# Expert tiles with Relu: the second bias leaves TensorE and is added by VectorE as it copies the tile out of PSUM

### What does this kernel compute?

```python
def _L1_ffn_ref(x, w_router, b_router, w1, b1, w2, b2):
    B, S, D, E = (4, 256, 128, 8)
    H = 2 * D
    scores = jax.nn.softmax(x @ w_router + b_router, axis=2)
    expert_probs = jnp.max(scores, axis=2)
    expert_idx = jnp.argmax(scores, axis=2)
    h = jax.nn.relu(jnp.einsum('bsd,edh->ebsh', x, w1) + b1[:, None, None, :])
    y = jnp.einsum('ebsh,ehd->ebsd', h, w2) + b2[:, None, None, :]
    onehot = jax.nn.one_hot(expert_idx, E, dtype=x.dtype)
    out = jnp.einsum('ebsd,bse->bsd', y, onehot)
    return out * expert_probs[..., None]
...
x = x + 0.5 * _L0_ffn_ref(_layernorm(x), ...)   # Gelu mixture, two experts a token
x = x + _L0_attn_ref(_layernorm(x), ...)
x = x + 0.5 * _L0_ffn_ref(_layernorm(x), ...)
x = x + 0.5 * _L1_ffn_ref(_layernorm(x), ...)   # Relu mixture
x = x + _L1_attn_ref(_layernorm(x), ...)        # a scan
x = x + 0.5 * _L1_ffn_ref(_layernorm(x), ...)   # Relu mixture
```

### Which lines change?

The bias `b2` of all experts (8 x 128 values) is loaded to all 128 partitions instead of one. TensorE's product of the row of ones is gone, and the first product with `dn1` starts the bank. VectorE loads the tile's expert into a register of its own and, in place of the copy, adds the expert's 128 columns of `b2f` to the bank. The row of ones and its memset are gone.

```diff
@@ -186,7 +186,6 @@
         b2f = carve(E * D).rearrange("p (e d) -> p e d", e=E)
-        one_row = carve(P)
@@ -520,7 +519,8 @@
             def relu_weights(which):
                 for dst, name in which:
-                    sp.dma_start(dst, t_in[name]).then_inc(relu_weights_in, 16)
+                    of = t_in[name].partition_broadcast(P) if name == "b2" else t_in[name]
+                    sp.dma_start(dst, of).then_inc(relu_weights_in, 16)
@@ -531,7 +531,7 @@
             sp.wait_ge(RT["up_done"], relus[0]["tile"])
-            relu_weights(((b2f[0:1], "b2"),))
+            relu_weights(((b2f, "b2"),))
@@ -698,10 +698,9 @@
                     to = ps[:, 4, 0:P]
-                    e.matmul(to, one_row[0:1], b2f[0:1, bass.ds(ex, 1), :].rearrange("p e d -> p (e d)"), start=True, stop=False)
                     for c in range(nf):
                         mm = e.matmul(to, hT1[:, n % 2, c, :],
-                                      dn1[:, bass.ds(ex, 1), c, :].rearrange("p e d -> p (e d)"), start=False, stop=(c == nf - 1))
+                                      dn1[:, bass.ds(ex, 1), c, :].rearrange("p e d -> p (e d)"), start=(c == 0), stop=(c == nf - 1))
@@ -1655,8 +1654,6 @@
-                else:
-                    e.memset(one_row[0:1], 1.0)
@@ -1674,11 +1671,17 @@
                 def rows_out(b, s, n):
+                    if kind == 1:
+                        if s == 0:
+                            e.wait_ge(RT["slots_ready"], st["half"] + b + 1)
+                            e.wait_ge(relu_weights_in, 48 * (relus.index(st) + 1))
+                        ex = e.value_load(expert_of[0:1, b, s:s + 1], min_val=0, max_val=E - 1)
                     e.wait_ge(RT["y_done"], n + 1)
                     if kind == 0:
                         ins = e.tensor_reduce(yt[:, b, s, :], ps[:, 4, 0:2 * D].rearrange("p (a d) -> p d a", a=2), AX.X, ALU.add)
                     else:
-                        ins = e.tensor_copy(yt[:, b, s, :], ps[:, 4, 0:P])
+                        ins = e.tensor_tensor(yt[:, b, s, :], ps[:, 4, 0:P],
+                                              b2f[:, bass.ds(ex, 1), :].rearrange("p e d -> p (e d)"), ALU.add)
                     ins.then_inc(RT["y_copied"], 1)
```

### What does the profiler show before the change?

One profiled execution on the slowest core, in us unless ns is written; L12 is line 12 of the kernel. 1 busy time (PEld: TensorE's weight loads), 2 busy tenths in 40 slices (PEclk: granted clock), 3 DMA queues, 4 the chain that ended last, 5 costly groups with the idle time before them and its releaser, 6 DMA issues.

```text
span 1440.5 us, 29122 instructions
## 1 busy us (share of the span) xinstructions
PE 1029.0 (71%) x10254; PEld 713.8 (50%) x10292; DVE 835.9 (58%) x1946; ACT 654.0 (45%) x1326; POOL 554.9 (39%) x514
## 2 busy tenths in 40 slices
PE   1289942589989899726997564924778888887594
PEld 1277841234444444315876443612556666665463
DVE  4354634877777787253545342337468887885432
ACT  2255530236766666723555231216646565651241
POOL 3432214852111120060440526025258787872242
PEclk9999975669999999957998775556669887875697
DMA  7413120000000000021320211011411111101132
GB/s 223 126 36 88 38 90 25 1 1 1 2 1 0 0 1 1 1 80 50 102 58 16 79 48 43 25 24 56 124 44 36 36 36 37 39 19 60 43 94 63
DMA packets 86198, 66.40 MB, mean 46 GB/s; under 512 B 23211, under 2 KB 78259, under 8 KB 85173
## 3 DMA queue, kind: packets, MB, share of 16 engines
q1 hardware_dynamic: 79925, 52.07, 12.1%
q0 software_dynamic: 6144, 12.60, 3.0%
HBM read 39.15 MB, written 25.48 MB: 45 GB/s over the span
## 4 chain that ended last, share of the span: by engine, by line
PE 50%; DVE 16%; issue 16%; ACT 9%; POOL 4%; DMA 3%; SPq 2%; DVEq 0%; POOLq 0%; ACTq 0%
PE ps L672 5%; PE ps L696 5%; PE ps L772 5%; PE ps L809 4%; PE ps L921 4%; PE ps L685 3%; PE ps L792 3%; DVE maxima L1736 3%; PE ps L893 3%; PE ps L703 2%; PE ps L675 2%; DVE arena L1807 2%; ACT arena L1227 2%; DVE xn L1576 2%; PE ps L628 2%
## 5 line engine op out<-in xcount | busy, mean ns | idle before, releaser
L1491 POOL TENSOR_TENSOR arena<-arena 128x512 f32<-128x512 f32 x126 | 214.8, 1725 | 94.4 <-ACT arena L1227 37.9
L1736 DVE TENSOR_REDUCE maxima<-ps 128x1 f32<-128x512 f32 (+3 forms) x320 | 191.7, 634 | 59.5 <-PE ps L775 39.6
L1227 ACT ACTIVATE arena<-ps 128x512 f32<-128x512 f32 x256 | 143.2, 596 | 115.2 <-PE ps L893 110.2
L1181 ACT ACTIVATE arena<-ps 128x1024 f32<-128x1024 f32 (+1 forms) x192 | 150.4, 812 | 72.7 <-PE ps L792 37.5
L1499 POOL DMA_INDIRECT xs_rows<-xn,slot_of x96 | 93.1, 970 | 228.4 <-DVE slot_of L1627 192.3
L1506 POOL DMA_INDIRECT arena<-ys_rows,slot_of x96 | 91.2, 950 | 222.1 <-DMA ys_rows<-arena 195.0
L1807 DVE TENSOR_TENSOR arena<-arena,ps 128x1024 f32<-128x1024 f32 x189 | 154.8, 857 | 24.4 <-PE ps L906 23.9
L772 PE MATMUL ps<-arena 128*128 128x512 bf16 (+3 forms) x362 | 117.0, 350 | 11.4 <-DVE maxima L1736 6.1
L1668 DVE TENSOR_TENSOR hT<-ps,hT 128x512 fp32r<-128x512 f32 x92 | 63.6, 691 | 95.5 <-ACT hT L1125 95.5
L696 PE MATMUL ps<-wdn,hT 128*128 x736 | 114.3, 299 | 5.2 <-DVE arena L1679 5.0
L661 PE MATMUL ps<-ident,arena 128*128 128x128 f32 x152 | 48.4, 319 | 85.4 <-issue 37.2
(11 more groups left out here) (215 smaller groups left out, 1986.7 us busy)
## 6 DMA issues: line engine op xcount, KB each, us to landing
arena<-xs_rows SPq DMA_DIRECT2D x12, 512.0 KB, 5.1
arena<-dn_dram SPq DMA_DIRECT2D x16, 256.0 KB, 3.7
ys_rows<-arena SPq DMA_DIRECT2D x8, 512.0 KB, 2.9
ys_rows<-arena SPq DMA_DIRECT2D x12, 320.0 KB, 2.4
xs_rows<-arena SPq DMA_DIRECT2D x2, 1472.0 KB, 9.1
arena<-xs_rows SPq DMA_DIRECT2D x8, 320.0 KB, 3.3
arena<-up_dram SPq DMA_DIRECT2D x8, 256.0 KB, 5.5
arena<-up_dram SPq DMA_DIRECT2D x2, 1024.0 KB
```

The lines of the kernel that those rows point to most:

```text
L1181: e.activation(probT[:, m % 2, 2 * pair:2 * pair + 2, 0:w], ps[:, 2 + 2 * pair:4 + 2 * pair, 0:w], ACT.Exp, scale=SCALE).then_inc(AT["exp_ ...
L1227: e.activation(to, ps[:, 4 + n % 2, :].rearrange("p (d m t) -> p t m d", d=DBK, t=TU), ACT.Exp, scale=-1.0).then_inc(SC["decay_ready"], 1)
L1491: e.tensor_tensor(hsf[t % 3][:, cols], decayf[u % 2][:, t4 * W + cols.start:t4 * W + cols.stop], hsf[(t - 1) % 3][:, cols], ALU.mult).then ...
L1736: e.tensor_reduce(maxf[:, at_max[0]:at_max[-1] + 1:max(1, at_max[-1] - at_max[0])], ps[:, n % 2, 0:ng * w].rearrange("p (g k) -> p g k", g ...
```

### How fast was the old version?

| | |
|---|---|
| median of 3 runs | 1480.34 us (1472.65 to 1480.38) |
| the profiled execution, its own time | 1442.34 us |
| its span, mean granted TensorE clock | 1440.5 us, 0.819 of full speed |
| TensorE busy with matmuls | 1029.0 us (71%) |
| VectorE busy | 835.9 us (58%) |
| ScalarE busy | 654.0 us (45%) |
| GpSimd busy | 554.9 us (39%) |

### What was expected?

It took TensorE to bound the kernel where the change acts. Savings of 6.2, 9.4, 5 and 6.2 us, summing to 26.8, less 2 us for tails, gave about 25 us off 1480.34: 1455 us, range 1445 to 1467.

### What happened to the run time?

The edit saved 2.8% of the run time.

The changed kernel takes 1408.54 us (median of 10 runs, 1399.74 to 1411.44), the kernel before 1471.61 us in the same series (10 runs, 1437.47 to 1482.81). The ratio is 0.9721, 95% interval 0.9667 to 0.9774; it leaves out the slower runs of either kernel, and as the kernel before scatters by 45 us and the changed one by 12, the medians lie further apart (63 us, 4.3%) than the ratio says.

What follows compares the result with a forecast made beforehand.

Steps and rivals of the forecast that it cites:

- The direction: Whole kernel: faster by over 0.5%, given a chance of 0.89.
- the removed term: Relu tiles: TensorE's bias product leaves the chain of waits, 0.41 us a tile at full clock, 0.72 us at half clock.
- twelve products of 0.72 us and one of 0.78: First Relu stage, second half: bias products on the chain at half clock, whose removal was to save 9.4 us.
- The same error stood in the base: Whole kernel: the time before the change, 1480.34 us, from which the net gain of about 25 us was taken.
- the sum: Relu halves of both stages: savings of 26.8 us in all, before 2 us set against them.
- 15 tiles of 0.41 us: First Relu stage, first half: bias products removed at full clock, 6.2 us saved.
- 5 and 6.2 us: Last stage, first and second half: savings expected from removing the bias product.
- 1.2 us off the last stage's first half: Last stage: TensorE would wait for the second half's rows, so 5 us counted in place of 6.2.
- the register load and the add hide in the loop: VectorE in the Relu tiles: its added work fits in idle time, 0.69 us before a copy of 0.29 us.
- the tails: Ends of the four Relu halves: longer evictions, each tile waiting for the one before, cost 2 us.
- The rival named for a slower end: Relu tiles: register load stalls VectorE over a microsecond each, VectorE sets the pace, 1495 us; slower by over 0.5%: 0.03.

### Why was the prediction wrong?

The main cause. The bias product spanned one row of TensorE's 128, between products that span all. With it in the loop, TensorE's granted clock stayed at half (0.50, 1.2 GHz) through a whole half of the Relu tiles in 9 of the 16 halves that were traced; with the product gone or spread over 128 rows, in none of 16. In the second half of the first stage it stayed down in every trace with the low product, and otherwise rose to full (2.4 GHz) within its first 8 us. The proof needs nothing taken off TensorE: with the product kept, but spread over 128 rows of 1/128, the kernel took 1408.22 us, the same as with the product removed (1408.54 us), while the kernel before took 1455.73 us in that series. With the one-row product put back into the changed kernel it took 1454.06 us, ratio to before 0.9985. In four traces of kernels whose product spans 1 or 32 rows, at least the second half of the first Relu stage ran at 0.50 each time and took 55.0 to 55.5 us; in the four others it reached full clock and took 32.0 to 35.9 us.

Point by point:

- The direction and the removed term were right, the size was not. The prediction had 25 us and a range down to 1445 us; measured were 1408.54 us, 63 us under the median of before in its series and 2.8% by the ratio.
- The step that failed: it priced the second half of the first Relu stage by the half clock in the trace, twelve products of 0.72 us and one of 0.78, 9.4 us. That took the clock of the trace as a given of the place. The half became 22.1 us shorter (55.0 to 32.9 us), because the clock itself hung on the product: in the kernel before TensorE was busy 28.00 of 28.00 us from 900 to 928 us and the clock stayed at 0.50.
- The same error stood in the base. The one trace of before, an execution of 1442 us, had only one of its halves at half clock, while its timed runs had a median of 1480 us. The prediction took the sum from the trace and subtracted it from the median, and did not ask what the 38 us between them were. A second trace of the same kernel (1468.5 us of span) shows them: two further halves at half clock, 53.4 us in place of 33.6 and a last stage of 90.0 us in place of 70.6. Those are gains of the change too, and none of them was in the sum. The timed runs of the kernel before bear this out: of 13, the shortest (1430.09 us) had a mean clock of 0.833 and the longest (1479.33 us) one of 0.797.
- The work itself was worth less than forecast, an error the other way. For the first half of the first stage the sum had 15 tiles of 0.41 us, 6.2 us; at full clock in both traces but for the first tiles, it became 4.7 us shorter. For the last stage, nearly all at full clock in both traces, it had 5 and 6.2 us; up to the first tile of the second half 2.8 us were gained, and from there on 0.2. Three things took the rest. A tile came every 1.5 to 1.7 us in place of 1.8 to 2.0, a gain near 0.3 us and not 0.41; the traces do not show why it is not the whole. They show only that TensorE's weight loader, waiting for no other engine, stood idle for 9.8 us in 30 tiles ahead of the product with `up1` against 2.8 us before, while 7.3 us ahead of the bias product's load went. In the first half, TensorE waited behind the routing work on VectorE: two tiles started 3.68 us apart there, 2.86 us before. And in the second half the gather of the first half's rows did not become faster: VectorE waited 4.87 us for it in the loop (1.4 us before), and TensorE's tiles behind it.
- The prediction took 1.2 us off the last stage's first half because TensorE might have to wait for the second half's rows. It did not wait: they are fetched at 1347.38 us and TensorE begins on them at 1350.21 us, right behind the first half's last products.
- VectorE's side was judged nearly rightly. The prediction let the register load and the add hide in the loop and set 2 us aside for the tails. The add with a column block picked by register takes 0.29 us like the copy. With the bias left out and no register loaded, the kernel took 1404.09 us, so the new work costs 4.5 us by the medians, whose ranges overlap, and 2.6 us by the traces.
- The rival named for a slower end, a register load that stalls VectorE for more than a microsecond a tile, did not occur: the load takes 0.30 us (median of 60), and 0.19 us of register arithmetic follow it.

What it is about the product that counts: with the product over 128 rows, and zeros in all but row 0 of its operand of ones, the kernel took 1413.56 us, ratio 0.98, and with all rows at 1/128 it took 1408.22 us, so neither the number of nonzero products nor TensorE's work in columns holds the clock down. With 32 rows it took 1454.92 us, as before. So it is the height of the instruction, at least among neighbours of 128 rows: heights between 32 and 128, and a loop of low products alone, were not run. The Trainium skill, "TensorEngine Tiling (Array Packing)", section "Key Properties", says that changing the tiling mode drains the engine, and its section "Available Configurations" lists 32 rows as a mode of its own. No trace shows in which mode a product is issued. The durations fit as far as they reach: a product of 1 or 32 rows takes 0.41 us from its weight load to the next one's, of 128 rows 0.22 us, and the weight loader stands idle 0.17 us ahead of the low one. That one such product a tile can also keep the clock from rising is measured; by what path it does so, through a switch or otherwise, is open. So is why some halves escape it: in the four traces with a low product, the first half of the first stage reached full clock in two, the first half of the last stage in one, and the second half of the last stage in all four.

The Trainium skill, "TensorE: Matmul & The Clock Gate", section "What's actually happening", has the clock throttled by default and released by activity. Here matmuls filled 43.25 of 44 us at a clock of 0.50, so busy time as a profile shows it was not enough, and the measurement decides.

### What carries over to other kernels?

A matmul of few rows among matmuls of 128 is not cheap because it is small: pad it to 128 rows (weights of 1/128, or zeros beside row 0, with the other operand in all 128 partitions) or take it off TensorE, and look at the granted clock of the stretch before and after. When a loop keeps TensorE busy and the clock stays at 0.50, ask what in the loop holds it there before you price anything by that clock. And when the timed runs scatter by per cents and the trace sits at their fast end, find what differs in a second trace first: here the scatter was the effect.

### What was not expected of the hardware?

- One low product a tile (0.41 us of about 1.9) can hold the clock at 0.50 for some 50 us at a time, and so it lengthens the half: 53.4 us against 33.6 us for the same instructions of the kernel before.
- Its removal steadied the time as well: runs from 1399.74 to 1411.44 us after the change (one more execution took 1417.28), 1437.47 to 1482.81 us before it.
- At full clock, a one-row weight load is hardly shorter than one of 128 rows (median 184 and 190 ns). The Trainium skill, "TensorE: Matmul & The Clock Gate", section "LDWEIGHTS (loading the stationary operand)", says so too: the load goes by columns and not by rows.
- Removing a 128-row product from TensorE and giving its work to VectorE was worth nothing that the medians show (1408.22 and 1408.54 us), though the Relu parts of the two traces differ by 5.1 us (134.5 and 129.4 us).
